# Expert weights loaded in the graph part, and pads issued after the first rows requests

## The edit

In the third unit SyncE loads expert 0's two weight arrays into both buffers of each. In visit A every weight load, that of the first two tiles too, is made only if the tile's expert is another than that of the tile two before it; otherwise the transfer is skipped and still counted. VectorE adds one column to the table, which says for a tile that it needs no pads. ScalarE reads it for the first three tiles; if all three need none, it waits until SyncE has asked for their rows before it writes the pads, and otherwise writes them at once.

```diff
-        tab = sb("tab", [P, K, 4], I32)
+        tab = sb("tab", [P, K, 5], I32)
...
+        begun = sem("begun")
...
-        TABLE = 32
+        TABLE = 33
...
                 if u >= 1:
                     store_packs(u - 1)
+                if u == 2:
+                    sp.wait_ge(packs_stored[0], 32)
+                    for s in range(2):
+                        sp.dma_start(w1buf[s][:, :, :].rearrange("p a n -> p (a n)").bitcast(FP32), w1_dram[0]).then_inc(w1_in[s], 16)
+                        sp.dma_start(w2buf[s][:, :, :].rearrange("p a n -> p (a n)").bitcast(FP32), w2_dram[0]).then_inc(w2_in[s], 16)
...
-                return load_words(SP_ENGINE, tab[t % VT:t % VT + 1, t // VT, :],
+                return load_words(SP_ENGINE, tab[t % VT:t % VT + 1, t // VT, 0:4],
...
-                if t % VT < 2:
+                if VT <= t < VT + 2:
                     sp.dma_start(dst, src).then_inc(sems[s], 16)
                 else:
                     sp.dma_start(dst, src, cond=new, bounds_check="skip_entire_dma").then_inc(sems[s], 16)
...
                 if t >= 1:
                     load_w(t - 1, w2_dram, w2buf, w2_in)
+            sp.sem_inc(begun, 1)
             of[EARLY] = entries(EARLY)
...
             act.wait_ge(table, TABLE)
+
+            prompt = [load_words(ACT_ENGINE, tab[t:t + 1, 0, 4:5], ((0, 1),))[0] for t in range(EARLY)]
+            free = act.snap(act.to_reg(1 + prompt[0] + prompt[1] + prompt[2]))
+            act.wait_ge(table, TABLE)
+            act.wait_ge(begun, free)
             for row in load_words(ACT_ENGINE, pad_row[0:1, 0, :], ((0, DUMMY - TILE),) * E):
                 act.dma_start(rows_a[bass.ds(row, TILE), :].rearrange("(p j) c -> p (j c)", j=J),
...
-                pe.wait_ge(w1_in[p], nth(t, 2, 16))
+                pe.wait_ge(w1_in[p], nth(t + 2, 2, 16))
...
-                pe.wait_ge(w2_in[p], nth(t, 2, 16))
+                pe.wait_ge(w2_in[p], nth(t + 2, 2, 16))
...
+            entry(V.scalar_tensor_tensor(tab[:, 0, 4:5], row_1[:, 0:1], last_row[:, 0:1], tile_early[:, :], ALU.add, ALU.is_le))
...
+            pool.sem_inc(begun, EARLY)
```

## The computation

```python
x = x + adj @ (layernorm(x) @ weight) + bias
xt = layernorm(x).reshape(N, D)
probs = softmax(xt @ Wr + br)
top_p, top_idx = top_k(probs, 2)
weights = top_p / top_p.sum(-1)
xe = normalise(xt) * ln_g[e] + ln_b[e]
h = gelu(einsum('end,edh->enh', xe, W1) + b1)
y = einsum('enh,ehd->end', h, W2) + b2
x = x + (weights * y[top_idx]).sum(1)
```

## Where the time went without the edit

| what | before |
|---|---|
| median of 3 runs | 507.13 us (503.77 to 507.44) |
| profiled execution, its own time | 504.12 us |
| span of the profile | 502.3 us |
| TensorE busy | 436.2 us (87%) |
| VectorE busy | 387.0 us (77%) |
| ScalarE busy | 279.3 us (56%) |
| GpSimd busy | 260.4 us (52%) |
| mean granted TensorE clock | 0.939 of full speed |

### Its profile

One profiled execution on the slowest core, in us unless ns is written; L12 is line 12 of the kernel. 1 busy time (PEld: TensorE's weight loads), 2 busy tenths in 40 slices (PEclk: granted clock), 3 DMA queues, 4 the chain that ended last, 5 costly groups with the idle time before them and its releaser, 6 DMA issues. The chain is left out here.

```text
span 502.3 us, 8564 instructions
## 1 busy us (share of the span) xinstructions
PE 436.2 (87%) x2269; PEld 343.4 (68%) x2269; DVE 387.0 (77%) x1238; ACT 279.3 (56%) x505; POOL 260.4 (52%) x255
## 2 busy tenths in 40 slices
PE   3899999999994047999799999979999999999940
PEld 2566767767673036888688888857888888888830
DVE  6668788887779417899689999975899999999840
ACT  4666558647541034666646666635666666666610
POOL 1000434633645620476656777774377677777772
PEclk9999999999996558999999999997999999999995
DMA  8979689887942497269989799894977566775110
GB/s 251 302 223 320 221 278 341 268 285 255 348 158 72 169 379 274 81 170 258 345 235 300 230 288 309 285 338 133 312 252 265 178 232 212 235 236 166 36 52 2
DMA packets 61648, 116.73 MB, mean 232 GB/s; under 512 B 14372, under 2 KB 31482, under 8 KB 61600
## 3 DMA queue, kind: packets, MB, share of 16 engines
q1 hardware_dynamic: 50336, 90.73, 57.1%
q0 software_dynamic: 10112, 21.21, 12.1%
q10 hardware_dynamic: 1152, 4.26, 2.2%
HBM read 94.75 MB, written 43.85 MB: 276 GB/s over the span
## 5 line engine op out<-in xcount | busy, mean ns | idle before, releaser
L1026 DVE TENSOR_TENSOR h_lo<-h,h_hi 128x512 fp32r<-128x512 f32 x176 | 123.1, 701 | 28.8 <-ACT h_hi L517 25.8
L1093 POOL DMA_INDIRECT rows_b<-xt x88 | 96.5, 1096 | 69.0 <-DVE xt L1031 48.7
L514 ACT ACTIVATE h<-bank,bbuf 128x512 f32<-128x512 f32 x176 | 119.5, 687 | 17.2 <-PE bank L673 16.5
L1097 POOL DMA_INDIRECT out_dram<-xt x88 | 97.8, 1111 | 50.1 <-DVE xt L1031 28.7
L1080 POOL DMA_INDIRECT rows_a<-rows,slot x64 | 64.4, 1006 | 113.2 <-DVE rows L906 89.3
L523 ACT ACTIVATE yT<-bank,bbuf 128x512 f32<-128x512 f32 x44 | 30.3, 690 | 99.8 <-PE bank L685 99.8
L671 PE MATMUL bank<-x_hi,w1buf 128*128 128x512 f32 x176 | 71.8, 408 | 11.7 <-DMA w1buf<-w_dram 9.1
L683 PE MATMUL bank<-h_hi,w2buf 128*128 128x512 f32 x176 | 73.1, 415 | 0.0
L672 PE MATMUL bank<-x_lo,w1buf 128*128 128x512 f32 x176 | 70.9, 403 | 0.0
L673 PE MATMUL bank<-x_hi,w1buf 128*128 128x512 f32 x176 | 70.7, 402 | 0.0
L685 PE MATMUL bank<-h_hi,w2buf 128*128 128x512 f32 x176 | 69.2, 393 | 0.0
(11 more groups left out here) (165 smaller groups left out, 663.4 us busy)
## 6 DMA issues: line engine op xcount, KB each, us to landing
w1buf<-w_dram SPq DMA_DIRECT2D x44, 512.0 KB
w2buf<-w_dram SPq DMA_DIRECT2D x44, 512.0 KB
adj_sb<-in_adj_dram SPq DMA_DIRECT2D x16, 1024.0 KB, 6.5
xt<-rows_a SPq DMA_DIRECT2D x22, 520.0 KB, 6.0
xt<-rows_b SPq DMA_DIRECT2D x22, 516.0 KB, 4.4
rows_b<-pad_tile SPq DMA_DIRECT2D x9, 516.0 KB, 7.9
rows_a<-pad_tile ACTq DMA_DIRECT2D x8, 520.0 KB, 12.7
x_ring<-in_x_dram SPq DMA_DIRECT2D x8, 512.0 KB, 9.0
```

What stands on the lines that cost most here:

```text
L514: act.activation(h[:, c, :], psH[c][:, :], ACT.Gelu, bias=bbuf[s][:, c:c + 1]).then_inc(gelu_done, 1)
L1026: V.tensor_tensor(h_lo[p][:, c, :], h[:, c, :], h_hi[p][:, c, :].bitcast(FP32), ALU.subtract).then_inc(h_split, 1)
L1093: G.indirect_dma_start(out=rows_b, out_offset=bass.IndirectOffsetOnAxis(ap=index[:, j, :], axis=0), in_=tile_rows(t)[:, j, 2:WA], in_offse ...
L1097: G.indirect_dma_start(out=out, out_offset=bass.IndirectOffsetOnAxis(ap=index[:, j, :], axis=0), in_=sum_of(t, j), in_offset=None, bounds_ ...
```

## Expected

The prediction took TensorE's waiting at the seam between graph and expert part as what changes: weight waits go, late pads take the gain back, the graph part adds nothing, a shift of -1 to +3 us; 508 us, range 502.5 to 513.

## Measured

New time over old: 1.0089, so slower.

The changed kernel took 511.24 us as the median of 16 runs (508.75 to 514.62), beside 507.03 us for the kernel before in as many runs. The ratio is 1.0089 with a 95% interval of 1.0063 to 1.0116: slower by about 0.9%.

A forecast was written before the change was run, and what follows sets the result against it.

The forecast's parts named there:

- The two waits for weights at the seam go: Between graph and expert part: TensorE's waits of 6.50 and 2.56 us for expert 0's weights vanish; first products at about 178.
- ScalarE takes that gain back: Expert part's start: pads begin at about 183, take 5 to 8 us; first Gelu at 190 to 193 instead of 184.61.
- The graph part takes 2 MB more and "I add nothing": Graph part near 56 us: next adjacency loads have some microseconds to spare, so 2 MB more adds nothing.
- The sum: Whole kernel: all effects together shift the time by between -1 and +3 us.
- pads at their full price: Expert part's start, in the clearly slower case: ScalarE's eight pad issues keep their 8.42 us.
- late adjacency loads: Graph part, in the clearly slower case: the adjacency loads come late by 2 to 3 us.
- The prediction's own way to a slower end: Pad issues keep 8.42 us and graph-part adjacency loads come 2 to 3 us late: about 513 us; slower by over 1%, 0.18.

## Looking back

### Why the prediction held in its range and was wrong about the graph part

The main cause of the measured loss of 0.89% (1.0063 to 1.0116) is the place of the weight loads. At the seam the gain from weights that are already there and the cost of pads that are written late cancel, so the loss is what the loads cost. The 2 MB that are put into the third unit of the graph part delay what is requested behind them, and the graph part ends later: its last product, which counts the tokens of each expert, came at 169.32 us instead of 163.16. With the same four loads added to the kernel before and nothing else changed, the time rose by 0.69% (0.25% to 1.12%). With all of the change but the loads moved behind the last store of packed weights, the difference was -0.17% (-0.50% to +0.17%). The late pads are no smaller a cost, only one that the early weights pay for: with the pads written at once and the loads left where they were, the difference was -0.17% as well (-0.45% to +0.11%), and with both edits -0.77% (-1.11% to -0.42%). So either cost is worth 0.6% to 1.1%, by whether the other is there too.

1. **The two waits for weights at the seam go.** This was right. The waits of 6.50 and 2.56 us for weights are no longer in the trace, and the first tile's products start 13.74 us after the count instead of 19.70.

2. **ScalarE takes that gain back.** This was right too, and nearly to the microsecond, in part because two misses offset each other. The prediction had the first Gelu at 190 to 193 us and the second tile at 190.5 to 194 us, with the count at 163.2: 27 to 30 us and 27 to 31 us behind it. They came 27.53 and 28.34 us behind it; before, the second tile started 28.25 us behind it. ScalarE waits for the third rows request, spends 4.35 us until its first pad, 7.96 us on issuing eight pads and 1.28 us on the Gelu table, and TensorE meanwhile stands for 8.85 us with the banks full. The first pad came 18.1 us behind the count where about 20 us were forecast, since the third rows request came 2 us sooner; and the pads took the top of the 5 to 8 us that they were given, as an issue cost 1.00 us instead of 1.05 us, hardly less. When ScalarE wrote the pads at once, with the loads still in the third unit, the second tile started 22.89 us behind the count, and the time fell from 0.89% above to 0.17% below the kernel before (0.9955 to 1.0011). The Trainium skill, "ScalarE: Activation LUTs", section "What ACT_TABLE_LOAD costs", gives about 1283 ns for the load of a table, and the trace agrees with 1.28 us; the further drain of about 1380 ns that it adds for a switch does not show here, where the next instruction starts at 196.74, right behind the load that began at 195.45, and where ScalarE had been idle for 28.91 us ahead of the load.

3. **The graph part takes 2 MB more and "I add nothing".** This is the step that failed. The term was sized by the adjacency loads, for which there was indeed time: no adjacency transfer held TensorE there. What had no time to spare were other transfers of the same queue. The tokens of a later unit came 2.88 us late for VectorE, and the store of packed weights held ScalarE for 4.97 us instead of 1.38 us, because ScalarE may not write a new pack into a buffer whose store has not landed. The copies of turned adjacency stand behind that wait in ScalarE's order, so TensorE waited 2.48 us for them. From the adjacency request at 70.88 us to the one at 95.88 us (71.65 and 101.20 after), 4.55 us were lost: 2.6 us are idle time of TensorE between 85 and 95 us, and about 1.7 us, by an estimate from the granted clock of the stretches of 1 us, are the clock: behind the last idle time, of 2.48 us, it stood at 0.50 of full speed, its level of 1.2 GHz, from 93 to 95 us, and at 0.72 and 0.58 in the microseconds before and after. The rest of the 6.16 us is 0.77 us that the change's execution was already late before the loads were issued, and some 0.8 us behind the last request, which I did not trace further. The Trainium skill, "DMA: Bandwidth & Descriptors", section "Queues, rings and completion order", says that each DMA engine takes the descriptors of a ring in order. The trace is in line with it, as the late transfers were all issued on SyncE's queue behind the four loads; but the DMA engines were busy throughout (a share of 1.04 from 70 to 75 us instead of 0.57), and no run separates the order in the queue from the lack of free time.

4. **The sum.** It was given as a shift of -1 to +3 us, with 508 us as likeliest. The seam's share of it, nothing, was right; the graph part's share was taken as 0 where the trace has about 5 us, of which 1.7 us were regained behind the first down-product (296.59 us from there to the last scatter before, 294.85 us after). What regained them was not traced. So the time of 511.24 us fell inside the range, in its upper part, and the change within 1%. That was partly luck: the forecast shift was about 1 us and the measured one 4.2 us, the interval of the ratio reaches beyond 1%, and the room up to 513 us had been left for pads at their full price and late adjacency loads, of which the second did not come. The prediction's own way to a slower end named late adjacency loads, the right stage but the wrong transfer.

What the loads cost in one execution varies. From the adjacency request at about 53 us to the count it took 109.96 us before, 115.35 us after, 111.89 us with the loads alone, and 114.42 us with the loads and the pads at once; in the two with the longest time, the clock fell. With the loads behind the last store it took 110.38 us, and with the pads at once as well 111.09 us. That the clock's fall makes the difference among the three kernels with early loads fits the rows, but no run held the clock still, so it isn't shown by itself. Part of such a delay also comes and goes without early loads: in the execution of 111.09 us ScalarE waited 3.17 us for a store of packed weights near 104 us, where it was 1.60 us before, and TensorE 0.99 us for ScalarE behind it.

### What to carry to other kernels

A transfer that is moved to an earlier, busy stage is priced by every transfer behind it on that queue, not only by the one that TensorE reads: look in that stage for the waits that are already above zero (here 1.38 us of ScalarE on a store), since a delay there is handed on: that wait grew by 3.59 us, and 2.48 us of waiting reached TensorE. When a wait is taken away, look at what the next engine must do before it can use the time: here eight pad issues and a table load stood ahead of the first Gelu, and postponing them behind the rows requests cost what the early weights had won. Loads behind the last store and pads at once gave 0.9923 (0.9889 to 0.9958) of the time before.

### What the runs showed of the hardware

Eight pad writes of 520 KB on ScalarE's queue took 7.96 us to issue with no weight load beside them, almost the 8.42 us of before, when two rows requests and two weight loads were issued in the same stretch. Beside three rows requests and no weight load, with the pads written at once, they took 9.77 us; a rows request of the same size on SyncE's queue took 0.34 us. I had expected the issues to become cheaper once the loads were gone. A single issue ranged from 0.34 to 1.11 us within the eight.

A weight load that was skipped by its condition held SyncE's queue for 0.08 to 0.13 us, where the loads that were made took about 1.25 to 1.7 us each at the seam. That, and a shorter stretch of reading table words, moved the third rows request from 20.3 to 13.8 us behind the count. The stretch from a weight load to the next rows request, in which SyncE reads four words of the table, was 1.8 to 1.9 us where ScalarE held the pads back, and 2.6 to 3.2 us in the four kernels where it was issuing pads meanwhile. In these runs, then, pads written at once go with later requests, though why the reading takes longer is not shown: with the weights in place the third request came 16.6 to 16.8 us behind the count.
